# Gate of tiles 4 to 7 of block 0 by an accumulating transfer, the gate transfers between two halves of an adjacency load

**Profiler page.** How to read it: one execution, slowest core, us unless ns; L and a number is a source line. 1 busy time by engine, 2 the same in 40 slices (tenths; PEclk the granted TensorE clock), 3 DMA queues, 4 the chain that set the end, 5 groups by cost and what they waited for, 6 DMA issues and landing times.

```text
span 224.7 us, 4508 instructions; the slowest of 8 cores (222.1 to 224.7 us)
## 1 busy us (share of the span) xinstructions
PE 208.4 (93%) x1729; PEld 122.7 (55%) x1729; DVE 168.3 (75%) x302; ACT 138.6 (62%) x206; POOL 38.4 (17%) x65
## 2 busy tenths in 40 slices
PE   1399998779999999999999999999999999999993
PEld 1099974335555555555555555555655555555551
DVE  0759994899999989999995589999638696552005
ACT  3196967678999666696975477799416275441000
POOL 2474960080000009100000510000006000000000
PEclk9999999999999999999999999999999999999999
DMA  6969999999991007989910297200006941000005
GB/s 119 290 253 191 141 187 228 186 174 197 187 172 23 1 3 98 169 142 197 211 32 3 41 165 170 93 3 0 0 3 94 173 138 67 3 0 3 0 0 187
DMA packets 14265, 24.41 MB, mean 109 GB/s; under 512 B 1059, under 2 KB 7971, under 8 KB 14244
## 3 DMA queue, kind: packets, MB, share of 16 engines
q0 software_dynamic: 9472, 15.47, 44.1%
q1 hardware_dynamic: 4624, 8.65, 12.4%
q10 hardware_dynamic: 148, 0.01, 0.0%
HBM read 21.24 MB, written 4.19 MB: 113 GB/s over the span
## 4 chain that ended last, share of the span: by engine, by line
PE 81%; DVE 8%; ACT 3%; DMA 3%; issue 3%; DVEq 0%; POOL 0%; ACTq 0%; POOLq 0%
PE acc L829 20%; PE acc L828 20%; PE acc L827 20%; PE acc L876 6%; PE acc L867 3%; PE acc_rest L840 3%; PE acc_rest L844 3%; DMA x_sb<-in_x 3%; PE acc_rest L842 3%; DVE score L642 2%; ACT open_d L396 1%; DVE prob_lo L649 1%; PE acc L889 1%; DVE best L570 1%; DVE stats L512 1%
## 5 line engine op out<-in xcount | busy, mean ns | idle before, releaser
L827 PE MATMUL acc<-h_hi,prob_hi 128*128 128x460 f16 x256 | 91.3, 357 | 1.1 <-DVE prob_lo L649 1.1
L829 PE MATMUL acc<-h_hi,prob_lo 128*128 128x460 f16 x256 | 91.4, 357 | 0.0
L828 PE MATMUL acc<-h_lo,prob_hi 128*128 128x460 f16 x256 | 91.4, 357 | 0.0
L436 ACT ACTIVATE prob<-score,dots 128x512 f32<-128x512 f32 x64 | 43.4, 715 | 21.3 <-DVE score L642 21.2
L656 DVE SCALAR_TENSOR_TENSOR prob_lo<-prob,prob_hi 128x1024 f16<-128x1024 f32 x30 | 36.7, 1223 | 11.8 <-ACT prob_hi L451 11.5
L451 ACT ACTIVATE prob_hi<-prob 128x1024 f16<-128x1024 f32 x30 | 31.7, 1057 | 16.8 <-PE acc L829 14.7
L829 PEld LDWEIGHTS acc<-h_hi,prob_lo 128*128 128x128 f16 x256 | 24.8, 97 | 25.0
L827 PEld LDWEIGHTS acc<-h_hi,prob_hi 128*128 128x128 f16 x256 | 24.7, 97 | 20.3 <-DVE prob_lo L649 1.6
L317 POOL DMA_DIRECT2D mask<-gate_row x11 | 14.4, 1795 | 121.5 <-ACT gate_row L425 121.5
L828 PEld LDWEIGHTS acc<-h_lo,prob_hi 128*128 128x128 f16 x256 | 24.8, 97 | 18.6
L642 DVE SCALAR_TENSOR_TENSOR score<-s_row,d_steep,mask 128x512 f32<-128x512 f32 x44 | 31.1, 749 | 0.0
(11 more groups left out here) (73 smaller groups left out, 203.5 us busy)
## 6 DMA issues: line engine op xcount, KB each, us to landing
mask<-in_adj POOLq DMA_DIRECT2D x16, 512.0 KB, 18.1
mask<-gate_row POOLq DMA_DIRECT2D x11, 512.0 KB, 8.8
x_sb<-in_x SPq DMA_DIRECT2D x8, 512.0 KB, 11.2
out<-x_sb SPq DMA_DIRECT2D x16, 256.0 KB, 3.0
h_hi<-h_full POOLq DMA_DIRECT2D x5, 256.0 KB, 11.4
w_src_b<-in_w_src SPq DMA_DIRECT2D x1, 256.0 KB, 5.7
score<-in_w_dst ACTq DMA_DIRECT2D x1, 2.0 KB
score<-in_b ACTq DMA_DIRECT2D x1, 0.0 KB
```

The costliest lines, as they stand in the source:

```text
L436: nc.scalar.activation(prob[:, q % 2, half, :], score[:, q % 2, half, :], ACT.Exp, bias=dots[:, j, 0:1]).then_inc(prob_ready, 1)
L827: nc.tensor.matmul(out_main, p_hi, hi[:, 0:MAIN], start=start, stop=False)
L828: nc.tensor.matmul(out_main, p_hi, lo[:, 0:MAIN], start=False, stop=False)
L829: last = nc.tensor.matmul(out_main, p_lo, hi[:, 0:MAIN], start=False, stop=stop)
```

**Old kernel.**

| | before |
|---|---|
| time, median of 3 runs | 226.03 us (225.99 to 226.26) |
| profiled execution, its time | 226.51 us |
| its span, slowest core (core 5) | 224.7 us |
| spans of the 8 cores | 222.1 to 224.7 us |
| granted TensorE clock | 0.997 to 1.000 |
| PE busy | 208.4 us (93%) |
| DVE busy | 168.3 us (75%) |
| ACT busy | 138.6 us (62%) |
| POOL busy | 38.4 us (17%) |

**Task.**

```python
h = jnp.maximum(_layernorm(x, axis=-1), 0.0)
s_src = jnp.einsum('bnh,h->bn', h, attn_w_src)
s_dst = jnp.einsum('bnh,h->bn', h, attn_w_dst)
scores = s_src[:, :, None] + s_dst[:, None, :] + attn_b[0]
scores = jax.nn.leaky_relu(scores, negative_slope=0.2)
adj = adj.astype(jnp.float32) + jnp.eye(N)[None]
scores = jnp.where(adj == 0, -jnp.inf, scores)
attn = jax.nn.softmax(scores, axis=-1)
out = x + jnp.einsum('bij,bjh->bih', attn, h)
```

**Patch.** VectorE now adds the gate to tiles 0 to 3 of block 0 only, and a third transfer does it for tiles 4 to 7 of that block. GpSimd issues two quarters of block 1's adjacency, then the three gate transfers of block 0, which wait for the gate row, and only then the other two quarters of block 1. Before, all four quarters were issued ahead of the gates. Blocks 1 to 3 keep their gates and their order.

```diff
-    DVE_GATED = (2 * GROUP, GROUP, GROUP, GROUP)
+    DVE_GATED = (GROUP, GROUP, GROUP, GROUP)
+    ADJ_AHEAD_OF_GATE = 2
@@ the end of GpSimd's program
             for k in H_HI_CAST:
                 cast_h(k)
-            for b in range(Q):
+            for g in range(ADJ_AHEAD_OF_GATE):
+                load_adj(1, g)
+            for g in range(DVE_GATED[0] // GROUP, G):
+                add_gate(0, g)
+            for g in range(ADJ_AHEAD_OF_GATE, G):
+                load_adj(1, g)
+            for b in range(1, Q):
                 if b + 1 < Q:
                     for g in range(G):
                         load_adj(b + 1, g)
```

**Estimate beforehand.** TensorE was taken to bound the kernel, with one stop left to win 0.2 to 0.4 us; a third quarter landing at about 61 us about cancels that: 226.03 + 0.2 = 226.2 us, range 225.5 to 227.9.

**Outcome.** Run time went up by 1.3%.

| | before | after |
|---|---|---|
| time, median | 226.01 us (225.94 to 226.26, 4 runs) | 229.01 us (227.93 to 229.79, 4 runs) |
| ratio, 95% interval | | 1.0128 [1.0085, 1.0170]: 1.3% slower |
| profiled execution: longest span | 224.7 us (core 5) | 227.1 us (core 3) |
| PE / DVE busy on that core | 208.4 / 168.3 us | 209.0 / 167.2 us |

A forecast was written before the change was run, and what follows sets the result against it.

The forecast's parts named there:

- Only one stop is left, 0.2 to 0.4 us can be won: TensorE from 48.7 us on: its only stop, 0.24 us before tile 4 for VectorE's low halves, limits the gain.
- The gate of tiles 4 to 7 is about in time, 6.2 us after its issue: Block 0: issued at 45.4 us on an idle queue, this gate lands at 51.6 us; VectorE wants it at 52.0.
- The third quarter is the tighter case, and beyond 60.7 us VectorE's lateness goes to TensorE nearly whole: Block 1's adjacency: VectorE wants this quarter at 60.64 us less 1.4; landing up to 60.7 us keeps the 0.4 us gain.
- It lands at about 61 us: Block 1's third quarter: sixth transfer of before, at 59.4 us, plus 1 to 2 us; put at 60.3 to 62 us.
- At 61 us gain and loss about cancel: Whole kernel: with the third quarter landing at 61 us, 226.03 + 0.2 = 226.2 us; within 0.2% had chance 0.42.
- The strongest way to the other side: Third quarter lands at 63 us, VectorE is 2.4 us later, kernel takes 228.0 us; slower had chance 0.37.

**Why the prediction was wrong.**

The prediction was 226.2 us with a range of 225.5 to 227.9, within 0.2% the likeliest; the kernel took 229.01 us, ratio 1.0128 [1.0085, 1.0170], outside the range. The main cause: GpSimd issues the third quarter of block 1's adjacency only behind the three gate transfers, it lands at 62.0 us in place of 50.9 (core 5), VectorE waits 2.8 to 3.8 us by core in front of its mask, and TensorE stops 1.2 to 2.2 us. Two terms of the sum failed: the landing of that quarter, put 0.6 to 1.6 us too early even with its full allowance, and a stretch at half clock behind the stop, which the sum left out. With the change whole and only the masks of the third and fourth quarter made one pair later, the wait and the stop were gone and the kernel took 225.67 us, ratio 0.9979 [0.9964, 0.9994].

- "Only one stop is left, 0.2 to 0.4 us can be won": right. VectorE's two additions (0.69 us each) went, the stop ahead of tile 4 went, and with the masks later the kernel is 0.4 us faster than before (225.67 us against 226.09 on the same chip), of which 0.24 is that stop; the later masks were not tried on the kernel before.
- "The gate of tiles 4 to 7 is about in time, 6.2 us after its issue": right. On core 3 it was issued at 44.27 us and took 6.2 us; VectorE scored tile 4 at 50.84 us without a wait.
- "The third quarter is the tighter case, and beyond 60.7 us VectorE's lateness goes to TensorE nearly whole": right as a mechanism. On core 5, counted from the first product of block 0, VectorE made that mask 2.0 us later than before (62.02 - 48.07 against 60.64 - 48.69), and TensorE began the work behind tile 8 2.0 us later (74.35 - 48.07 against 72.98 - 48.69).
- "It lands at about 61 us": this is the step that failed first. I took the sixth transfer of before, which landed 14.0 us after the gate row was there, and added 1 to 2 us for the third gate and for the idle queue. Measured were 16.6 to 17.6 us by core, so the term was 2.6 to 3.6 us. That it landed at 61.9 and 62.0 us on the two slowest cores, just inside the 60.3 to 62 us that I had named, is luck: the gate row was there at 44.3 and 44.8 us and not at 45.4. Counting places in the queue holds only while the queue is kept full. Here GpSimd can issue no load until the gate row is there: the transfers of core 5 had a share of 0.07 from 44 to 46 us, those of core 3 fell to 0.60, and to 0.70 once more between the last gate and the quarter. The trace of before had what the sum needed: a first gate on an idle queue took 6.2 us, and the last two of the six transfers issued from 30 us on landed at 55.9 and 59.4 us, 3.5 us apart. From the gate row on that is 6.2 + 3 x 3.5 = 16.7 us, an estimate from these figures, and it would have been right to within 0.9 us.
- The order alone does not lose the time. With the order changed but only two gate transfers, the quarter landed 13.4 to 15.2 us after the gate row, though as the fifth; the fifth of before took 10.5. That ran in 226.29 us, ratio 1.0008 [0.9996, 1.0020], because VectorE, without its lead of 1.4 us, came 15.2 us after the gate row. The third gate adds 2.7 us on average.
- The half clock was not in the sum at all, and it is the second term that failed. TensorE was full, stopped for 2.2 us on core 3, and then ran from 66 to 70 us at a granted clock of 0.57 to 0.58: tile 6 took 4.32 us where it takes 2.64, so 1.7 us on that core. The Trainium skill, "TensorE: Matmul & The Clock Gate", Part 1, says that the gate knows only a half and a full rate; the trace agrees, with products that start 0.38 us apart against 0.19 or 0.20, and 1.00 on both sides of the stretch. In three of four executions of the change the slowest core was one with a mean clock of 0.990 to 0.992, and the longest span was 227.1 to 228.0 us; in the fourth no core's mean clock was under 0.995, and it was 226.1 us, against 224.3 us on average before. With the stop filled by eight idle products it was 226.55 us on average, and no core was under 0.995. So, as an estimate from few executions, about 2 us of the loss is the stop and what follows it on VectorE, and 0.6 to 1 us on average the half clock. That the half clock comes from the stop is likely and not shown: it never came where TensorE had no such stop (0 of 160 spans with the masks later or with the order alone), but the products that filled the stop bring a scatter of their own.
- "At 61 us gain and loss about cancel": by its own terms the sum there is 226.03 - 0.4 + 0.3 = 225.9 us and not 226.2, a slip that does not decide. With the measured 16.6 to 17.6 us behind a gate row at 45.4 us the same terms give 226.9 to 227.9 us, so the landing alone stays within the range; with 1.7 us of half clock on the core that is slowest they reach 229.6. The execution with no core's mean clock under 0.995 took 227.93 us, the three others 228.86 to 229.79 us.
- The time goes by the slowest of eight cores. The wait for the quarter was between 2.8 and 3.8 us by core, and I had reckoned with one value.

The strongest way to the other side had the mechanism right: VectorE 2.4 us later at that quarter and 228.0 us. Core 3 had just that, its mask at 14.4 us after the first product in place of 11.95; only the clock behind it was missing.

The trade can also be lost at the other end: with all four quarters ahead of the three gates, the score of tile 4 waited 3.0 to 5.4 us for its gate and the kernel took 229.43 us, ratio 1.0140 [1.0116, 1.0164]. The transfers can't be parted over two queues as they are: the Trainium skill, "DMA: Bandwidth & Descriptors", section "SWDGE vs HWDGE vs iDMA", ties both casting and accumulating transfers to GpSimd. In the trace all of both kinds stand on GpSimd's queue (16 casting loads of the adjacency, 5 casts of `h`, 12 gate transfers); no run here tried another.

**What to carry to other kernels.**

When an issue that waits for a late value is put ahead of loads that wait for nothing, the loads inherit the wait: take the landing from the time of the issue and an emptied queue (here 6.2 us for the first transfer and 3.5 us for each one behind it), not from the place in the order. Before VectorE is given less work, look at what its next transfer has to spare at the earlier time, and move its consumer first: here one line that made two masks a pair later turned 229.01 us into 225.67. Sum such a wait for the worst core, and price a stop of TensorE of some 2 us with the slow stretch that may follow it, here 1.7 us.

**What the runs showed of the hardware.**

- In the profiled executions of the change and of the third gate with all four quarters ahead of it (16 cores), a TensorE that had been full kept its clock over stops up to 1.77 us and had a stretch at half clock behind stops of 2.07, 2.20 and 2.75 us, from 66 to 70 us in the windows of core 3 of the change. Those are the stops that were seen; whether anything else has a part in it stays open.
- Five products into an unread bank, added to either kernel, brought times 2.0 to 3.4 us above the longest span (all four executions of the filled stop), and 2.7 us in one of four (the kernel before), where all other kernels have 1.74 to 1.87 us; with eight products it was 1.76 to 1.82. Its cause wasn't found.
- Three gate transfers from an idle queue landed some 3.5 us apart, and the load behind them 4 us after the last. The transfers had a share of 0.70 from 56 to 58 us, between the last gate and the load (core 3 of the change).
